# A spectral layer in fp32: GpSimd's copies, two loads, the slice work and two weight transfers change places

## The diff under test

GpSimd copies the first high part of an image's second slice while the chain of the image before still runs, and copies its low part only after two tiles of that image are normalised. The loads behind the first two stores are issued one store sooner. In the slices' first two tiles the matmul, the high and the low parts are placed half a tile later (from the third tile on), and VectorE's low parts of tiles 0 and 1 follow the normalisation instead of preceding it. The last two quarters of w1 go from ScalarE's queue to the load queue, behind the last image load.

```diff
@@ block.sync
+            load_weights(sp, 0, 2)
+            sp.wait_ge(a_sums, B * A_TILES // SLOTS_A * SLOTS_A)
+            load_weights(sp, 0, 3)
             sp.wait_ge(a_sums, B * A_TILES)
             load_weights(sp, 1, 0)
...
                 for t in range(TILES):
                     store(b, t)
-                    if t >= BEHIND:
+                    if 1 <= t <= BEHIND:
+                        next_load(b, t - 1)
+                    elif t > BEHIND + 1:
                         next_load(b, t - BEHIND)
@@ block.tensor, image
-                    if t % SL_TILES == 0 and not (last and nxt == SL):
+                    new_slice = t % SL_TILES == 0 and not (last and nxt == SL)
+                    if new_slice and t == 0:
                         kh_inverse(b + nxt // SL, nxt % SL)
                     pixels(image, 2 * t)
+                    if new_slice and t > 0:
+                        kh_inverse(b + nxt // SL, nxt % SL)
@@ block.scalar
-                if piece == PIECES - 1:
-                    act.wait_ge(a_sums, B * A_TILES // SLOTS_A * SLOTS_A)
-                load_weights(act, 0, piece)
+                if piece < PIECES // 2:
+                    load_weights(act, 0, piece)
...
-                    if t % SL_TILES < JJ and not (last and nxt == SL):
-                        high_parts(b + nxt // SL, nxt % SL, t % SL_TILES)
                     for g in (2 * t, 2 * t + 1):
+                        if g % 2 == (t > 1) and t % SL_TILES < JJ and not (last and nxt == SL):
+                            high_parts(b + nxt // SL, nxt % SL, t % SL_TILES)
@@ block.vector, image
-                    if t % SL_TILES < JJ and not (last and nxt == SL) and (t > 0 or first):
-                        low_parts(b + nxt // SL, nxt % SL, t % SL_TILES)
                     if not first and t in DVE_NORM_AT:
                         norm(before(image), DVE_NORM_AT[t])
                     r = at_ring(image, t)[1]
                     for g in (2 * t, 2 * t + 1):
+                        if (g % 2 == (t > 1) and t % SL_TILES < JJ and not (last and nxt == SL)
+                                and (t > 0 or first)):
+                            low_parts(b + nxt // SL, nxt % SL, t % SL_TILES)
@@ block.gpsimd
-            def copies(b, sl, jj):
+            def copies(b, sl, jj, hi=True, lo=True):
...
-                pool.wait_ge(high, QUAD * (n + 1))
-                pool.sem_inc(pool_turn, 1)
-                nc.gpsimd.tensor_copy(part[1], part[0].bitcast(F32)).then_inc(copied, 1)
+                if hi:
+                    pool.wait_ge(high, QUAD * (n + 1))
+                    pool.sem_inc(pool_turn, 1)
+                    nc.gpsimd.tensor_copy(part[1], part[0].bitcast(F32)).then_inc(copied, 1)
+                if not lo:
+                    return
...
                     for jj in range(JJ):
-                        copies(b, sl, jj)
+                        if b > 0 and (sl, jj) == (1, 0):
+                            pool.wait_ge(normed, len(DVE_NORMS) * (b - 1) + LEAD)
+                            copies(b, sl, jj, hi=False)
+                        else:
+                            copies(b, sl, jj)
...
                 if not last:
                     for jj in range(JJ):
                         copies(b + 1, 0, jj)
+                    copies(b + 1, 1, 0, lo=False)
+                    pool.wait_ge(copied, 2 * JJ * (SL * (b + 1) + 1) + 1)
                 root(b)
```

## The computation

```python
x_ft = jnp.fft.rfft2(x, axes=(-2, -1))
top = jnp.einsum('bixy,ioxy->boxy', x_ft[:, :, :MX, :MY], w1)          # MX = MY = 16
bot = jnp.einsum('bixy,ioxy->boxy', x_ft[:, :, H - MX:, :MY], w2)
x_spec = jnp.fft.irfft2(out_ft, s=(H, W), axes=(-2, -1))               # out_ft holds top and bot
x_loc = jnp.einsum('oi,bixy->boxy', conv_w, x) + conv_b[None, :, None, None]
h = jax.nn.gelu(x_spec + x_loc + x, approximate=False)
# then group normalisation of h: 32 groups of 2 channels, with gn_w and gn_b
```

## Baseline

| | before |
|---|---|
| median of 3 runs | 2234.17 us (2233.5 to 2236.03) |
| the profiled execution, its span | 2226.46 us, 2224.7 us |
| TensorE, VectorE busy | 85%, 72% |
| ScalarE, GpSimd busy | 56%, 27% |
| DMA over the span | 837.59 MB, mean 376 GB/s |

### One profiled run, no edit

How to read it: one execution, slowest core, us unless ns; L and a number is a source line. 1 busy time by engine, 2 the same in 40 slices (tenths; PEclk the granted TensorE clock), 3 DMA queues, 4 the chain that set the end, 5 groups by cost and what they waited for, 6 DMA issues and landing times. The chain is left out here.

```text
span 2224.7 us, 30222 instructions
## 1 busy us (share of the span) xinstructions
PE 1888.0 (85%) x11844; PEld 1047.4 (47%) x11844; DVE 1608.3 (72%) x2218; ACT 1235.9 (56%) x1471; POOL 594.7 (27%) x306
## 2 busy tenths in 40 slices
PE   6878877887887598989999989889899999898990
PEld 2333433333335455555555555555555555555550
DVE  2433443343345479898998998998989989999883
ACT  0221121131133466777777767867777777777772
POOL 0000000000000243353434434434344344344420
PEclk9999999999999799999999999999999999999995
DMA  9999999999997925999999999999999999999897
GB/s 381 408 410 408 407 408 406 409 409 406 408 406 319 349 108 205 408 367 365 425 368 386 405 364 395 393 369 426 351 374 404 363 397 394 364 426 369 362 416 321
DMA packets 168877, 837.59 MB, mean 376 GB/s; under 512 B 15136, under 2 KB 36512, under 8 KB 102176
## 3 DMA queue, kind: packets, MB, share of 16 engines
q1 hardware_dynamic: 167296, 822.82, 93.0%
q10 hardware_dynamic: 1440, 12.85, 1.4%
HBM read 562.97 MB, written 272.63 MB: 376 GB/s over the span
## 5 line engine op out<-in xcount | busy, mean ns | idle before, releaser
L562 PE MATMUL ps_main<-head,mix 128*128 128x512 f32 x1664 | 873.3, 612 | 66.9 <-DMA head<-in_x 45.0
L575 PE MATMUL ps_main<-idft_w,row_modes 128*128 128x256 f32 x2048 | 793.1, 474 | 0.0
L575 PEld LDWEIGHTS ps_main<-idft_w,row_modes 128*128 128x128 f32 x2048 | 383.5, 192 | 470.9 <-issue 470.9
L784 DVE BATCH_NORM_STATS2 stats<-head 128x6 f32<-128x512 f32 x832 | 521.3, 681 | 89.5 <-ACT head L675 87.3
L675 ACT ACTIVATE head<-ps_main,params 128x1024 f32<-128x1024 f32 x416 | 459.6, 1112 | 211.2 <-PE ps_main L575 208.9
L855 POOL CAST row_modes<-row_modes 32x2048 fp32r<-32x2048 f32 x128 | 252.4, 1972 | 1095.9 <-ACT row_modes L651 1080.1
L760 DVE TENSOR_TENSOR row_modes<-ps_slice,row_modes 32x512 fp32r<-32x512 f32 x512 | 352.8, 689 | 26.9 <-ACT row_modes L651 9.3
L615 ACT COPY spec<-cols 32x512 f32<-32x512 f32 x62 | 66.6, 1075 | 546.0 <-DVE cols L721 544.8
L859 POOL CAST row_modes<-row_modes 32x2048 fp32r<-32x2048 f32 x128 | 285.8, 2233 | 247.4 <-DVE row_modes L760 235.8
L651 ACT CAST row_modes<-ps_slice 32x512 fp32r<-32x512 f32 x512 | 307.4, 600 | 78.0 <-PE ps_slice L534 68.6
L463 PE MATMUL ps_extra<-head,dft_h 64*64 64x512 f32 x2048 | 252.1, 620 | 81.3 <-DMA head<-in_x 75.6
(11 more groups left out here) (54 smaller groups left out, 876.2 us busy)
## 6 DMA issues: line engine op xcount, KB each, us to landing
head<-in_x SPq DMA_DIRECT2D x464, 1024.0 KB, 11.1
out<-head SPq DMA_DIRECT2D x208, 1024.0 KB, 12.7
tail<-in_x SPq DMA_DIRECT2D x48, 1024.0 KB, 12.2
out<-tail SPq DMA_DIRECT2D x48, 1024.0 KB, 12.3
head<-in_w ACTq DMA_DIRECT2D x6, 2048.0 KB, 11.3
modes<-mixed_modes SPq DMA_DIRECT2D x124, 64.0 KB, 6.1
head<-in_w SPq DMA_DIRECT2D x2, 2048.0 KB, 13.7
mixed_modes<-spec SPq DMA_DIRECT2D x3, 1024.0 KB, 5.4
```

Source lines behind the costliest of these rows:

```text
L562: pe.matmul(ps_main[:, 2 * (g % 2) + k, :], mix[:], ring[r][:, o:o + BANK], start=True, stop=True, skip_group_check=True)
L575: mm = pe.matmul(bank[:, a * W:(a + 1) * W], rows[sl % 2][:, row, :], idft_w[:], start=False, stop=True, skip_group_check=True)
L784: nc.vector.bn_stats(stats[:, 2 * g + k, :], ring[r][:, o:o + BANK]).then_inc(bn, 1)
```

## Forecast, written ahead of the run

It took bytes to bound the spectral stage, and a nearly always busy TensorE, waiting for x only, the pixel stage. Savings of 5 + 36 + 2 = 43 us gave 2191 us, between 2160 and 2224.

## On the chip

Run time went down by 2.7%.

The changed kernel takes 2173.93 us (median of 4 runs, 2169.76 to 2178.73) against 2234.57 us: a ratio of 0.9728, 95% interval 0.9703 to 0.9753, 60.6 us less. The profiled execution took 2178.73 us, the longest of the four. The one profiled before took 2226.46 us, less than all timed runs of that kernel (from 2233.5 here, from 2228.84 beside the later runs), so the two traces hold 47.7 of the 60.6 us.

What follows compares the result with a forecast made beforehand.

Steps and rivals of the forecast that it cites:

- its sum, 5 + 36 + 2 us: Whole kernel: 5 us from the spectral stage, 36 from TensorE's waits for x, 2 from hidden slice work; 43 us saved.
- A weight quarter taken out of the x stream saves 5 us: Spectral stage: 2 MB moved behind the last image load, at 401 GB/s, ends the stage about 5 us sooner.
- The chain's last operation and the first two normalisations take 3 us less: Pixel stage, image end: without GpSimd's copies beside them, L809 (1.73 us) and the pair (4.18 us) take about 3 us less.
- The second load leaves 6 to 9 us sooner: Pixel stage, after an image's end: issued one store earlier, the second load leaves some 6 to 9 us sooner.
- TensorE waits for x only; 70% of these waits vanish, 36 us: Pixel stage: TensorE's only waits are for x, 51.4 us over some 14 images; 70% counted as saved, 36 us.
- The moved slice work is hidden and worth 2 us: Pixel stage: the postponed slice work was taken as hidden, saving 2 us more.
- The strongest way to the other side, early loads that hold back stores 2 and 3, and late copies: Pixel stage: loads delay stores, late slice copies stop TensorE at tile 4, 1.5 us an image; about 2255 us; slower 0.08.

## Review

### Why the prediction was right, and where its sum was not

The time was forecast at 2191 us (2160 to 2224) and came out at 2173.93 us: 60.6 us saved, where its sum, 5 + 36 + 2 us, had 43. The main cause of the 60.6 us: after an image's end the two loads stand one store further ahead in the queue, and GpSimd's copies keep off VectorE's last chain operation and first two normalisations, so that stores and loads leave earlier. Putting the two early loads back alone costs 22.0 us, putting GpSimd's order back alone 20.6 us, both together 43.0 us. In the traces the mean rate of the transfers in the 40 us around an image's end rose from 329 to 359 GB/s; with both put back it was 330.

- *A weight quarter taken out of the x stream saves 5 us.* Right: the mixing begins 7.2 us sooner in the traces, and with the quarters put back alone the kernel took 2180.40 us, 6.5 us more.
- *The chain's last operation and the first two normalisations take 3 us less.* Right: 1.73 to 0.22 us and 4.18 to 2.60 us, 3.1 us together. But the forecast had the first store leave behind the pair; it waits for the first normalisation alone, which took 1.35 us before and after, and the pair's loss lay in its second half. An earlier operation of the chain now meets a copy and takes 0.36 us instead of 0.22. So the first store leaves only 1.37 us earlier (4.95 instead of 6.32 us after the group-mean matmul, which marks the image's end). With only GpSimd's wait for the two normalisations removed the whole gain was lost (2197.38 us). The Trainium skill, SBUF — State Buffer, section "SBUF: two separate sides", states that VectorE and GpSimd share one pair of SBUF ports as an exclusive lock, which an operation with two SBUF inputs or in a two-port mode takes whole. The traces agree: an operation on 128 x 1 elements took 1.73 us beside a copy of 1.89 us, and 0.22 us without one.
- *The second load leaves 6 to 9 us sooner.* Right: 19.06 to 11.77 us, 7.3 us. But its time alone does not set the gain: with the loads and GpSimd's order put back it still left 3.0 us sooner than before (16.04 us), and the pixel stage was no shorter. The first load, of which the forecast said nothing, leaves 3.5 us sooner, and with the third store no longer queued ahead of it. With the loads put back alone it was issued at the same 8.92 us but behind that store, and the kernel took 22.0 us more.
- *TensorE waits for x only; 70% of these waits vanish, 36 us.* This is the step that failed, and that its size fits is luck. The pixel stage is 39.9 us shorter in the traces, but the waits for x fell by 4.1 us alone (55.7 to 51.6). TensorE did not wait for x only: the kernel before also has 16.0 us of waits for the low parts and 26.6 us for the GELU. The first vanished, the second fell by 15.5 us, and TensorE was busy 5.6 us less. Transfers and TensorE are nearly level here: after the change TensorE is busy 95% of the stage, at a DMA share of 0.98. The stage moves 507 MB, at 382 GB/s before and 394 after; after an image's end the stretch in which transfers run short ends about 11 us earlier (one image of each trace compared). The sum of the waits for x neither bounds nor measures the gain: with GpSimd's order put back it was 46.4 us, less than after the change, in a stage 17.2 us longer. How much of GpSimd's part comes by earlier loads and how much by TensorE's shorter waits for the GELU and for copies was not separated.
- *The moved slice work is hidden and worth 2 us.* Right as far as shown: with it put back alone the kernel took 2172.1 us, no difference that can be measured, and the wait for low parts did not return. Nor was it there with the loads and GpSimd's order put back and the slice work moved. So either part of the change removes this wait, and in that second kernel, whose pixel stage took 1327.0 us against 1326.5 before, its going shortened nothing.
- *The strongest way to the other side, early loads that hold back stores 2 and 3, and late copies.* The loss didn't come. The third store does leave later for the first load ahead of it (9.4 us after the group-mean matmul, 7.5 with the loads put back alone), but sooner than before (12.0), and for late copies TensorE's weight loads wait 3.2 us in the whole pixel stage.

Of the 60.6 us, 49.1 are accounted for by the three parts put back singly (22.0, 20.6, 6.5). The other 11.5 appear only in the timed runs, as the difference between the kernel before and the one with loads, GpSimd's order and weights put back (2216.94 plus 6.5). The traces of these two are equally long in the pixel stage, so what it consists of is open; that the slice work matters when the loads are late was not tried by itself, and the intervals of the runs, some 6 us to either side, leave its size uncertain.

### What to carry to other kernels

Where two resources are nearly level, list the waits of one to find the place, but price a change by when the scarce stretch of the other ends; the sum of one wait can stay, or even fall, in a slower kernel. Look at what a helper engine does in the few microseconds of a chain that everything hangs on: a copy that can wait until the first results are out should wait. In an in-order queue of stores and loads, the place of a load behind one store more or less counts at the moment when the queue has just run dry.

### What the runs showed of the hardware

- TensorE's clock fell behind waits of 2.19 to 3.36 us, and the length of the wait alone did not decide it. With the loads put back TensorE stood 3.36 us at once, then ran at a granted clock of 0.57 (1.2 GHz for most of the stretch), and four matmuls took 3.68 instead of 1.98 us. In the changed kernel the clock stayed at 1.00 around a wait of 2.36 us at 1564.84 us, but behind its longest wait, 2.79 us, it was 0.50 for 12 us (the column ahead of the DMA share):

```profile
1562.00:1572.00 10.00, 7.40 (x27) 4.02 (x26) 9.72 (x15) 8.40 (x9) 5.67 (x3) 1.00 1.02 429
```

```profile
861.90 3.78 PE L567 MATMUL ps_main<-head,mix 128*128 128x512 f32 x4 [2.79 <-DMA head<-in_x]
```

```profile
862.00:874.00 12.00, 12.00 (x47) 7.61 (x47) 10.78 (x16) 3.52 (x5) 1.18 (x1) 0.50 1.01 426
```

  The Trainium skill, TensorE: Matmul & The Clock Gate, section "Part 1: The HAM clock gate", states that the throttled clock is the default and that activity releases it; the drop behind a standstill agrees.
- A fallen clock need not lengthen an image. With the slice work put back the clock fell to 0.57 from 1042 to 1046 us, behind a wait of 2.19 us. TensorE was busy longer in that image than in the same image of the changed kernel, but the image was not longer; first with the slice work put back, then the changed kernel:

```profile
1013.32:1098.23 84.91, 81.73 (x391) 48.45 (x390) 78.63 (x115) 67.23 (x77) 36.72 (x20) 0.98 0.98 395
```

```profile
1023.13:1108.45 85.32, 80.89 (x390) 47.92 (x389) 80.14 (x115) 67.22 (x77) 35.74 (x20) 1.00 0.96 390
```

- The changed kernel's four runs took 2169.76, 2170.21, 2177.64 and 2178.73 us, at mean granted clocks of 0.974, 0.973, 0.965 and 0.967. The profiled one is the last. Its first two images took 90.53 and 88.81 us at clocks of 0.92 and 0.94; with the weight quarters put back they took 86.02 and 85.64 us, at 0.98 both. That is 7.7 of the 8.4 us by which that pixel stage was shorter. So about 8 us between executions go with drops of the clock, which begin here behind waits of 2.79 and 2.43 us; that the clock causes the difference was not tested.
